# Cross-attention inputs fetched into dead buffers two stages earlier, norm statistics beside the writes, and dispatch weights folded by transfers

**Trace summary.** One profiled execution on the slowest core, in us unless ns is written; L12 is line 12 of the kernel. 1 busy time (PEld: TensorE's weight loads), 2 busy tenths in 40 slices (PEclk: granted clock), 3 DMA queues, 4 the chain that ended last, 5 costly groups with the idle time before them and its releaser, 6 DMA issues. The chain is left out here.

```text
span 1708.6 us, 27865 instructions
## 1 busy us (share of the span) xinstructions
PE 1299.2 (76%) x8523; PEld 819.9 (48%) x8548; DVE 1044.0 (61%) x1747; ACT 735.3 (43%) x2236; POOL 472.2 (28%) x454
## 2 busy tenths in 40 slices
PE   4976614799992298043888888778888877999999
PEld 2645501377772187021555555323333324566667
DVE  4444475133337611945677777479999972777676
ACT  1335503322224044021788888466666632422221
POOL 0322176333320000420000000058888870000000
PEclk9997857899996599565899999789999996999999
DMA  2001164500000000004000000000000002000000
GB/s 85 0 0 22 26 198 123 178 10 12 9 13 0 3 0 0 0 2 105 1 0 0 0 0 0 26 0 1 1 0 0 1 25 87 1 7 13 6 6 19
DMA packets 59055, 41.90 MB, mean 25 GB/s; under 512 B 36545, under 2 KB 54081, under 8 KB 58433
## 3 DMA queue, kind: packets, MB, share of 16 engines
q1 hardware_dynamic: 19474, 31.43, 5.9%
q10 hardware_dynamic: 39392, 7.81, 2.2%
q0 software_dynamic: 144, 2.10, 0.3%
HBM read 35.04 MB, written 6.29 MB: 24 GB/s over the span
## 5 line engine op out<-in xcount | busy, mean ns | idle before, releaser
L1344 ACT ACTIVATE exp_scores<-p_score,neg_score_max 128x128 f32<-128x128 f32 x512 | 182.2, 385 | 27.5 <-DVE neg_score_max L1407 27.5
L1585 PE MATMUL p_slots_in<-logits,x_slots_in 128*128 128x512 f32 x256 | 133.9, 614 | 30.0 <-ACT x_slots_in L1650 22.5
L1829 PEld LDWEIGHTS p_y<-slots_out,exp_t 128*128 128x128 f32 x1024 | 130.8, 192 | 38.3 <-issue 30.9
L1861 ACT ACTIVATE exp_t<-p_comb 128x512 f32<-128x512 f32 x128 | 76.4, 597 | 162.9 <-PE p_comb L1820 129.2
L1577 PE MATMUL p_logit<-phi_t,x_slots_in_t 128*128 128x512 f32 x256 | 136.8, 624 | 1.3 <-ACT logits L1631 0.8
L1535 POOL TENSOR_TENSOR logits<-logits,slot_max 128x2048 f32<-128x2048 f32 x32 | 116.5, 3641 | 65.0 <-DVE neg_expert_max L1674 40.7
L1818 PE MATMUL p_comb<-x_t,phi_t 128*128 (+1 forms) x256 | 132.8, 601 | 2.0 <-POOL slot_sel L1808 1.7
L1829 PE MATMUL p_y<-slots_out,exp_t 128*128 128x128 f32 x1024 | 131.2, 275 | 1.2
L1674 DVE TENSOR_REDUCE neg_expert_max<-logits 128x32 f32<-128x2048 f32 x32 | 119.3, 3728 | 0.0
L1545 POOL TENSOR_TENSOR logits<-logits,dispatch_sums 128x2048 f32<-128x2048 f32 x32 | 116.5, 3643 | 0.0
L1344 ACT ACTIVATION_READ_ACCUMULATOR exp_scores<-p_score,neg_score_max 128x1 f32 x512 | 115.4, 225 | 0.0
(11 more groups left out here) (261 smaller groups left out, 2752.8 us busy)
## 6 DMA issues: line engine op xcount, KB each, us to landing
toeplitz<-in_fir_taps SPq DMA_DIRECT2D x16, 1024.0 KB, 10.5
expert_w<-in_expert_w SPq DMA_DIRECT2D x1, 4096.0 KB
x_res<-in_x SPq DMA_DIRECT2D x4, 512.0 KB, 10.6
scratch_blocks<-diag_blocks ACTq DMA_DIRECT2D x32, 64.0 KB, 1.8
low<-scratch_blocks SPq DMA_DIRECT2D x1, 2048.0 KB
scratch_inv<-inv POOLq DMA_DIRECT2D x1, 2048.0 KB, 7.9
inv_blocks<-scratch_inv ACTq DMA_DIRECT2D x64, 32.0 KB, 1.8
mask<-in_mask SPq DMA_DIRECT2D x4, 512.0 KB, 7.0
```

The lines of the kernel that those rows point to most:

```text
L1344: ins = act.activation(e[:, u, h, :], p_s[k][:, j * S:(j + 1) * S], ACT.Exp, bias=nmx[:, u, h:h + 1], accum_out=sm[:, u, h:h + 1])
L1585: mm = pe.matmul(p_x[q][:, :], xs[:, (v - USE) % 2, :], lg[:, (v - USE) % NL, 512 * q:512 * q + 512], start=False, stop=True, skip_group_c ...
L1829: mm = pe.matmul(p_y[u][:, j * D:(j + 1) * D], ec[:, u, k, j * S:(j + 1) * S], g.yt[:, k, :], start=k == 0 and j == 0, stop=k == ET - 1, s ...
```

**Timings so far.**

| What | Value |
|---|---|
| Time, median of 3 runs | 1708.77 us (1706.66 to 1709.95) |
| The profiled execution | 1710.42 us, span 1708.6 us |
| TensorE (PE) busy | 1299.2 us, 76% |
| VectorE (DVE) busy | 1044.0 us, 61% |
| ScalarE (ACT) busy | 735.3 us, 43% |
| GpSimd (POOL) busy | 472.2 us, 28% |
| Output projection, first to last work | 747.0 to 774.4 us |
| Cross-attention, first instruction to last add | 775.3 to 1086.6 us |
| Dispatch, first instruction | 1087.9 us |

**Reference program.**

```python
def reference(x, ctx_1024, mask_BxSxS2_ik1, ...):
    x = x + attn(layernorm(x), ...)                       # delta rule, two filters, a gate that mixes four branches
    x = x + xattn(layernorm(x), ctx_1024, ctx_1024, mask_BxSxS2_ik1, Wq, Wk, Wv, Wo)
    x = x + ffn(layernorm(x), phi_w, phi_b, expert_w, expert_b)
    return x

def xattn(query, key, value, mask, Wq, Wk, Wv, Wo):
    m = mask[:, None, :, :] != 0
    scores = jnp.einsum('bhqd,bhkd->bhqk', q, k) / jnp.sqrt(jnp.float32(D_K))
    scores = jnp.where(m, scores, jnp.float32(-1000000000.0))
    p_attn = jnp.where(m, softmax(scores), 0.0)
    return (p_attn @ v) @ Wo.T

def ffn(x, phi_w, phi_b, expert_w, expert_b):
    logits = (jnp.einsum('tzd,ed->tze', x, phi_w) + phi_b).reshape(t, z, n, p)
    D, C = softmax(logits, axis=3), softmax(logits, axis=2)
    X_tilde = tanh(layernorm(clip(jnp.einsum('tznp,tzd->npd', D, x))))
    Y_tilde = jnp.einsum('npd,ndH->npH', X_tilde, expert_w) + expert_b[:, None, :]
    return jnp.einsum('tznp,npH->tzH', C, Y_tilde)
```

**Patch.** Mask, context and cross-attention weights are fetched during branch statistics and mix. The mask goes into the key part of `qkv`, the context into `hst`; both are no longer read by then. The mask's bias and flags are made sequence by sequence in the gate. The statistics of x are taken in the loops that write x (output projection and cross-attention), and the output projection also finishes mean and reciprocal deviation. Dispatch reads rows 1 to 127 of `phi_t` straight into rows 0 to 126 of `g.phi`, `phi_b` into row 127, and row 0 of `phi_t` into all partitions of a second tile, which VectorE subtracts; the eight matmuls and four copies of the folding are gone, as are the two constants.

```diff
@@ branch_statistics
+            @block.sync
+            def _(sp):
+                for n in range(4):
+                    r = slice(8 * n, 8 * n + 8)
+                    sp.dma_start(g.mask[:, r, :], io.mask[r].rearrange("b q k -> q b k")).then_inc(g.mask_in, 16)
+                for t, src in zip(g.xw, (io.xwq, io.xwk, io.xwv, io.xwo)):
+                    sp.dma_start(t[:, :], src).then_inc(g.xw_in, 16)
@@ gate, vector
+                dve.wait_ge(g.mask_in, 4 * 16)
                 with dve.Fori(0, B // 2) as i:
                     for u in range(2):
...
                         dve.tensor_copy(stt[:, u, :], p_s[u][:, 0:S]).then_inc(stt_done, 1)
+                        dve.tensor_scalar(at(g.mbias, b), at(g.mask, b), 0.0, MASKED, ALU.is_equal, ALU.mult)\
+                           .then_inc(bias_done, 1)
+                        dve.wait_ge(bias_done, b + 1)
+                        dve.tensor_reduce(g.valid[:, bass.ds(b, 1)], at(g.mbias, b), AX.X, ALU.max).then_inc(key_max, 1)
+                dve.wait_ge(key_max, B)
+                dve.tensor_scalar(g.valid[:, :], g.valid[:, :], 0.0, None, ALU.is_equal).then_inc(key_max, 1)
@@ mix
+            @block.sync
+            def _(sp):
+                for n in range(4):
+                    r = slice(8 * n, 8 * n + 8)
+                    sp.dma_start(g.hst[:, r, :], io.ctx[r].rearrange("b k d -> k b d")).then_inc(g.ctx_in, 16)
@@ project_out
+                act.wait_ge(var_done, 1)
+                act.activation(g.rstd[:, :], g.rstd[:, :], ACT.Sqrt).then_inc(root_done, 1)
...
                         dve.tensor_tensor(at(g.x, b), at(g.x, b), p_o[u][:, 0:D], ALU.add).then_inc(added, 1)
+                    for u in range(2):
+                        b = 2 * i + u
+                        dve.wait_ge(added, ready(b))
+                        dve.bn_stats(at(g.bn, b), at(g.x, b)).then_inc(stats_done, 1)
+                dve.wait_ge(stats_done, B)
+                mean_and_rstd(dve, Steps(dve, dve9), g, var_done, root_done)
@@ mean_and_rstd
     for b in range(B):
-        step.mark(dve.bn_stats(stats[:, b, :], g.x[:, b, :]))
-    step.wait()
-    for b in range(B):
-        step.mark(dve.bn_aggr(g.mv[:, b, :], stats[:, b, :]))
+        step.mark(dve.bn_aggr(g.mv[:, b, :], g.bn[:, b, :]))
@@ cross_attention
-                for t, src in ((wq, io.xwq), (wk, io.xwk), (wv, io.xwv), (wo, io.xwo)):
-                    sp.dma_start(t[:, :], src).then_inc(w_in, 16)
-                for n in range(4):
-                    r = slice(8 * n, 8 * n + 8)
-                    sp.dma_start(mask[:, r, :], io.mask[r].rearrange("b q k -> q b k")).then_inc(m_in, 16)
-                    sp.dma_start(ctx[:, r, :], io.ctx[r].rearrange("b k d -> k b d")).then_inc(c_in, 16)
...
-                mean_and_rstd(dve, step, g, stats, var_done, root_done)
...
-                step.mark(dve.tensor_scalar(mbias[:, :, :], mask[:, :, :], 0.0, MASKED, ALU.is_equal, ALU.mult))
-                step.wait()
-                step.mark(dve.tensor_reduce(valid[:, :], mbias[:, :, :], AX.X, ALU.max))
-                step.wait()
-                step.mark(dve.tensor_scalar(valid[:, :], valid[:, :], 0.0, None, ALU.is_equal))
...
                     if there(t + 2):
                         inputs(t + 2, u)
+                    if there(t - 2):
+                        dve.wait_ge(added, t - 1)
+                        dve.bn_stats(at(g.bn, t - 2), at(g.x, t - 2))
@@ dispatch
-                sp.dma_start(raw[:, :], io.phi_t).then_inc(w_in, 16)
-                sp.dma_start(pb[:, :], io.phi_b.unsqueeze(0)).then_inc(w_in, 16)
+                sp.dma_start(g.phi[0:D - 1, :], io.phi_t[1:D, :]).then_inc(w_in, 16)
+                sp.dma_start(first[:, :], io.phi_t[0, :].partition_broadcast(128)).then_inc(w_in, 16)
+                sp.dma_start(g.phi[D - 1:D, :], io.phi_b.unsqueeze(0)).then_inc(w_in, 16)
...
-                pe.wait_ge(w_in, 32)
-                for q in range(QC):
-                    c = slice(512 * q, 512 * q + 512)
-                    if q >= 2:
-                        pe.wait_ge(phi_out, q - 1)
-                    pe.matmul(p_l[q % 2][:, :], g.phimap, raw[:, c], start=True, stop=False)
-                    pe.matmul(p_l[q % 2][:, :], g.lastrow[0:1, :], pb[:, c], start=False, stop=True).then_inc(phi_mm, 1)
+                pe.wait_ge(phi_done, 1)
...
-                for q in range(QC):
-                    act.wait_ge(phi_mm, q + 1)
-                    act.activation(g.phi[:, 512 * q:512 * q + 512], p_l[q % 2][:, :], ACT.Copy).then_inc(phi_out, 1)
-                act.wait_ge(phi_out, QC)
...
+                dve.wait_ge(w_in, 48)
+                dve.tensor_tensor(g.phi[0:D - 1, :], g.phi[0:D - 1, :], first[0:D - 1, :], ALU.subtract).then_inc(phi_done, 1)
@@ build
+            g.mask = g.qkv[:, :, D:2 * D].bitcast(I32)
+            g.mbias, g.valid = m1.sb("mask_bias", [128, B, S], BF16), m1.sb("any_key", [128, B])
+            g.xw = [m1.sb(n, [128, D]) for n in ("xwq", "xwk", "xwv", "xwo")]
```

More of the change, by code:

```diff
@@ L854, in gate @@
             m.sem(n) for n in ("gw_in", "st_done", "stt_mm", "stt_done", "hid_mm", "hid_done", "lg_mm", "gate_zero"))
+        bias_done, key_max = m.sem("mask_bias_done"), m.sem("key_max")
         dve7, act7, to_act = m.sem("dve7"), m.sem("act7"), m.sem("to_act")
@@ L1055, in project_out @@
             m.sem(n) for n in ("wo_in", "wo_done", "on_done", "ot_mm", "ot_done", "out_mm"))
-        added = m.sem("added9")
+        added, stats_done, dve9, var_done, root_done = (
+            m.sem(n) for n in ("added9", "x_stats_done", "dve9", "x_var", "x_root"))
         with nc.Block() as block:
@@ L1113, in _, with mean_and_rstd @@
                         dve.tensor_tensor(at(g.x, b), at(g.x, b), p_o[u][:, 0:D], ALU.add).then_inc(added, 1)
-def mean_and_rstd(dve, step, g, stats, var_done, root_done):
+                    for u in range(2):
[4 more added lines that the diff above has]
+                mean_and_rstd(dve, Steps(dve, dve9), g, var_done, root_done)
+def mean_and_rstd(dve, step, g, var_done, root_done):
     for b in range(B):
-        step.mark(dve.bn_stats(stats[:, b, :], g.x[:, b, :]))
-    step.wait()
-    for b in range(B):
-        step.mark(dve.bn_aggr(g.mv[:, b, :], stats[:, b, :]))
+        step.mark(dve.bn_aggr(g.mv[:, b, :], g.bn[:, b, :]))
     step.wait()
@@ L1159, in cross_attention @@
     with Memory(nc) as m:
[L1160 to L1163, removed]
         identb = m.sb("ident_bf", [128, 128], BF16)
-        wq, wk, wv, wo = (m.sb(n, [128, D]) for n in ("xwq", "xwk", "xwv", "xwo"))
-        stats = m.sb("bn_x", [128, B, 6])
+        (wq, wk, wv, wo), mbias, valid, ctx = g.xw, g.mbias, g.valid, g.hst
         xc = m.sb("xn_ctx", [128, 2, 2, D])
@@ L1176, in cross_attention @@
         rs = m.sb("inv_sums", [128, XH, XD])
-        rst = m.sb("inv_sums_t", [128, S])
-        ot = m.sb("heads_t", [128, S])
+        rst, ot = g.norm[:, 0:16, :].rearrange("p b k -> p (b k)"), g.onorm
         p_i, p_o = m.ps("p_in_proj"), m.ps("p_heads")
@@ L1181, in cross_attention @@
         p_s = [m.ps(f"p_score{k}") for k in range(NB)]
-        w_in, c_in, m_in = (m.sem(n) for n in ("xw_in", "ctx_in", "mask_in"))
-        setup, dve_x, var_done, root_done = (m.sem(n) for n in ("x_setup", "dve_x", "x_var", "x_root"))
+        setup, dve_x = m.sem("x_setup"), m.sem("dve_x")
         xn_done, ctx_done, tr_mm, xct_done, proj_mm, q_done, k_done, vz_done = (
@@ L1194, in cross_attention @@
         with nc.Block() as block:
-            @block.sync
-            def _(sp):
-                for t, src in ((wq, io.xwq), (wk, io.xwk), (wv, io.xwv), (wo, io.xwo)):
-                    sp.dma_start(t[:, :], src).then_inc(w_in, 16)
-                for n in range(4):
-                    r = slice(8 * n, 8 * n + 8)
-                    sp.dma_start(mask[:, r, :], io.mask[r].rearrange("b q k -> q b k")).then_inc(m_in, 16)
-                    sp.dma_start(ctx[:, r, :], io.ctx[r].rearrange("b k d -> k b d")).then_inc(c_in, 16)
             @block.gpsimd
@@ L1207, in _ @@
                 pool.tensor_copy(identb[:, :], g.ident).then_inc(setup, 1)
-                pool.wait_ge(c_in, 4 * 16)
+                pool.wait_ge(g.ctx_in, 4 * 16)
                 pool.sem_inc(ctx_done, CREDIT)
@@ L1218, in _ @@
             def _(pe):
-                pe.wait_ge(w_in, 4 * 16)
-                pe.wait_ge(setup, 4)
+                pe.wait_ge(g.xw_in, 4 * 16)
+                pe.wait_ge(setup, 3)
                 pe.sem_inc(tr_mm, CREDIT)
@@ L1314, in _ @@
             def _(act):
-                act.wait_ge(var_done, 1)
-                act.activation(g.rstd[:, :], g.rstd[:, :], ACT.Sqrt).then_inc(root_done, 1)
-                act.wait_ge(setup, 4)
+                act.wait_ge(setup, 3)
                 act.sem_inc(exp_done, NB)
@@ L1380, in _ @@
                 step = Steps(dve, dve_x)
-                mean_and_rstd(dve, step, g, stats, var_done, root_done)
```

(36 more changed lines are left out.)

**Outcome.** Slower: a run takes 0.55% more time than it did.

The changed kernel takes 1716.76 us, the median of five runs (1715.0 to 1720.14), against 1706.66 us for the kernel before (1706.45 to 1709.95). The ratio is 1.0055, with a 95% interval of 1.0039 to 1.0071: slower by 7 to 12 us. The profiled execution of after took 1720.14 us, its span is 1718.4 us, 9.8 us longer than the span of before.

What follows compares the result with a forecast made beforehand. Two stage starts were taken to bound the kernel where the change acts: cross-attention's first transpose and dispatch's first logits. The sum was 1708.8 - 18.5 + 24.5, so 1715 us, range 1704 to 1724.

Steps and rivals of the forecast that it cites:

- The shorter start of cross-attention: Cross-attention prologue: transfers and mask arithmetic move under earlier stages, so the first transpose comes near 781, saving 19 us.
- The weights on one engine: Dispatch: one engine moves all 1.04 MB in 40 us, broadcast share 2.5 us more; first logits 24 to 25 us later.
- The statistics inside the loops: Loops that take the statistics in: they cost perhaps 1 us, taken off the 19 us saved before cross-attention's first transpose.
- The sum: Whole kernel: 1708.8 - 18.5 + 24.5, so 1715 us, range 1704 to 1724.
- The way to the other side: Dispatch: transfer over 16 engines lands in some 6 us, first logits 12 us earlier, about 1679 us; chance of faster 0.22.

**Why the prediction was right on the direction, and where a step missed.**

The main cause: the weights of dispatch now come in a transfer of 127 rows, and one DMA engine moved all of it. Its data was complete 45.95 us after the first issue, at a DMA share of 0.06 and 26 to 27 GB/s, and for 40 of these microseconds no compute engine had work. With the same bytes in two transfers, of 112 and 15 rows, it was 9.5 us, and the kernel fell from 1716.76 to 1680.82 us.

- **The shorter start of cross-attention** was priced at 19 us (first transpose near 781). It came at 781.78, 18.4 us earlier than before. The transfers and the mask arithmetic left the path as forecast: from the end of the last residual add to the first transpose 6.40 us are left of 25.77, so 19.4 us less, and 6.4 us in the three other kernels with this part. That 781 itself was met so closely is partly luck: the loop ahead began 2.4 us earlier than before and took 3.4 us longer, and neither was in the sum. With the folding put back on TensorE and all else as changed, the kernel took 1695.06 us beside 1710.26 us for the kernel before, so this part alone gains 13 us (8 to 18).
- **The weights on one engine** were priced at 40 us for the 1.04 MB at the 26 GB/s that one of sixteen engines had shown, 2.5 us for the broadcast, and 24 to 25 us of delay in all. Dispatch took 25.96 us more to its first logits (49.31 against 23.35 us). In the trace the 127 packets of 8 KB follow one another from 1071.6 to 1113.1 us, 41.5 us, and the engine's share of the broadcast comes behind them and takes the 2.5 us. The step was argued from 127 rows not dividing evenly among 16 engines. That argument was too coarse, and for 127 it came out right by luck: 126 rows don't divide evenly among 16 either, and a kernel that moved 126 rows and then 1 took 1678.57 us, with the data there in 8.5 us. The trouble is not a remainder; 127 is prime, so no count from 2 to 16 divides it.
- The Trainium skill, "DMA: Bandwidth & Descriptors", section "Why a DMA increments its semaphore by 16 and not by 1", states that the count of engines is the largest number up to 16 that divides the slowest dimensions, and names 127 partitions as a case of one engine. Both runs agree: 127 rows ran at a share of 0.06, and 126 rows did not wait 40 us. The packets bear it out for 126 too: for the same bytes the queue carried 14 packets of 4 bytes more with 126 and 1 rows than with 127, and 30 more with 112 and 15, which, at one for each engine that takes part, makes 14 engines for 126 rows and one for 127.
- **The statistics inside the loops** were charged perhaps 1 us, and about that is what they took, though not inside the loops. In the output projection VectorE's wait for TensorE in a pair of sequences shrank from 1.0 to about 0.6 us and swallowed them: between the first and the last of GpSimd's products the changed loop took 24.3 us in the kernel that folds on TensorE, against 24.2 us before. (In the profile of the changed kernel it took 27.6 us; the 3.4 us went with TensorE's granted clock, as told below.) At the end of cross-attention the last statistic stands behind the last add. From the start of that add to dispatch's first instruction it took 2.23 us instead of 1.56, 0.7 us more, and 2.23 to 2.24 us in all four kernels with this loop.
- **The sum** was 1715 us, 6 us over the 1708.8 us known then; measured were 1716.76 us, 9.4 us by the ratio over the kernel before of the same runs. Dispatch began 17.5 us earlier instead of 18.5, and its first logits lost 26.0 us instead of 24.5, as one DMA engine's price was 1 to 2 us short; that makes 8.5 us, and the rest is within what the runs of one kernel differ by (1715.0 to 1720.14 us).
- **The way to the other side**, a transfer that spreads and a time of about 1679 us, is what splitting the 127 rows into 112 and 15, or 126 and 1, then gave: 1680.82 and 1678.57 us. The time was right and the condition was not met in the kernel as changed. The parts were a little off: the data took 9.5 and 8.5 us from the first issue instead of some 6, and the first logits came 10.5 and 11.5 us sooner within dispatch instead of 12.

What stays open: the four kernels that are alike up to dispatch reach the output projection at different times (GpSimd's first product between 742.66 and 749.04 us), so the 1.3 us by which the end of the changed kernel lags its first logits was not followed up.

**What to carry to other kernels.**

Before rows are cut off a load, look at which counts up to 16 divide the rows that are left: take 112 and 15, or 126 and 1, rather than 127, which here ran on one engine. In a profile the sign is a DMA share near 0.06 at 26 to 27 GB/s with all engines idle. When two parts of a change push against each other, price them stage by stage; here a gain of 18 us and a loss of 26 us showed as half a per cent, and one more transfer instruction turned it into a gain of 1.7%.

**What the runs showed of the hardware that was not expected.**

A transfer on one engine also held up the queue that issued it. The next issue on SyncE took 16.72 us in the changed kernel, against 0.36 us for the same broadcast behind the 112 and 15 rows. Most of the broadcast moved only after that, between 1087.5 and 1091 us. That cost nothing here, because its share on the engine with the 127 rows came behind them in any case: in the trace those rows end at 1113.1 us and the broadcast at 1115.6.

In the output projection TensorE's clock rose at different times for the same work. Stretches of 6 us, with the granted clock as the third number from the end, first of the kernel before:

```profile
747.00:753.00 6.00, 4.31 (x15) 3.07 (x16) 1.43 (x5) 1.54 (x6) 2.68 (x8) 0.50 0.00 0
753.00:759.00 6.00, 5.10 (x24) 3.46 (x24) 2.16 (x8) 1.45 (x6) 2.61 (x7) 0.87 0.00 0
759.00:765.00 6.00, 4.83 (x25) 3.12 (x24) 2.02 (x8) 1.97 (x8) 3.03 (x8) 1.00 0.00 0
```

Then of the changed kernel:

```profile
744.60:750.60 6.00, 4.31 (x15) 3.08 (x16) 2.27 (x9) 1.53 (x6) 2.69 (x8) 0.50 0.00 0
...
756.60:762.60 6.00, 5.30 (x22) 4.10 (x21) 3.03 (x12) 1.47 (x6) 2.27 (x6) 0.50 0.00 0
762.60:768.60 6.00, 5.30 (x22) 4.08 (x21) 3.32 (x13) 1.47 (x6) 2.27 (x6) 0.50 0.00 0
768.60:775.80 7.20, 5.28 (x24) 3.39 (x22) 4.64 (x19) 1.98 (x8) 2.27 (x6) 0.85 0.00 0
```

And of the kernel with the folding on TensorE, which has the changed loop too:

```profile
748.40:754.40 6.00, 4.27 (x15) 3.03 (x15) 2.22 (x9) 1.52 (x6) 2.64 (x8) 0.50 0.00 0
754.40:760.40 6.00, 5.10 (x24) 3.49 (x24) 3.60 (x16) 1.47 (x7) 2.64 (x8) 0.88 0.00 0
```

After 69 to 70 us in which TensorE had nothing to do, it worked at 1.2 GHz (0.50) at first in all three; the rise to 2.4 GHz came within the second stretch in the first and the third, and only in the last one in the changed kernel. A pair of sequences takes 1.88 us at the lower level and 1.53 to 1.57 at the higher, so such a difference is worth 3.4 us in one stage, and single profiles should not be compared closer than that.
